# Five row tiles for z, an unrolled attention program, experts split once per batch, and VectorE's first maximum ahead of its last copy

## The chip, the cores and the metric

The kernel runs on one core of a Trainium2 chip. The metric is the device time of one execution in microseconds (us). Three runs of the kernel before took 2426.78, 2429.72 and 2431.78 us; the median is 2429.72 us.

## The reference

There are 16 graphs of 512 nodes with 512 features. Layer 0 picks one of four expert weights per graph, multiplies, aggregates over the adjacency, normalises per expert over all graphs (a batch norm, so layer 0 of all 16 graphs must be done before layer 1 of the first) and adds the result to x under a layer norm. Layer 1 is attention with 16 heads of 32 and a bias that is twice the adjacency, then a residual and a layer norm.

```python
top1 = argmax(x.mean(1) @ router_w + router_b)          # one expert per graph
out  = adj @ (x @ expert_w[top1])                       # layer 0
y    = relu(batch_norm_per_expert(out))                 # statistics over all graphs
x1   = layernorm(x + y)
q, k, v = x1 @ Wq.T, x1 @ Wk.T, x1 @ Wv.T               # 16 heads of 32
p    = softmax(q @ k.T * 512**-0.5 + 2 * adj)           # rows of zeros give p = 0
result = layernorm(x1 + (p @ v) @ Wo.T)
```

## The kernel before, in words

Every engine has its own program, and they meet only at semaphores. A matrix product in full precision is made of three fp32r products of a high part and a low part (PARTS), so each operand is split: ScalarE copies (rounds) the high part, VectorE subtracts it for the low part.

**Layer 0** is a loop over 16 graphs. PE makes z = adj-weighted x (`z_tiles`, 48 matmuls), then the expert product (`out_tile`, 48 matmuls). `score` and `pick` on VectorE choose the expert. Before the loop all four experts are split once into `w_exp` (ScalarE `expert_high`; the low parts are shared between GpSimd, L433, and VectorE, L1010); in each graph ScalarE copies the chosen expert's two parts into `w_sel` (`pick_expert` part 0 and 1). The four attention weights are split at the end of layer 0 (`weight_high`, `weight_low`), between the last statistics and the batch norm's chain.

**Layer 1** runs graph by graph, in 16 steps for each graph `b` (four groups of four heads, times four row tiles). In step `s` PE makes the scores of step `s+1` (L621; heads 0 to 2, then head 3, which reuses head 0's bank and so waits for head 0's maximum), one projection of 12 matmuls out of a table of SLOTS (L606: q, k, v for this or the next graph, o for the graph before), the transposes of the exponentials of step `s` (L652), and in every second step the product with v (L636). VectorE adds the bias and takes the row maximum (`bias_and_max`, L1177), ScalarE makes the exponential (L891), and the transposes are copied out by ScalarE (heads 0 to 2, in steps 3 to 6 also head 3) and by VectorE (`copy_probT` of head 3, L1191). In steps 8 and 9 (XT_EARLY) the slot's projection stands behind the transposes, and a transpose of the next graph's x1 (L586) stands in its place.

The tile **z** is one buffer of four row tiles with three uses in a row: the residual of graph b-1 (`add_residual`, `out_norm`, stored by GpSimd's `store_out` at L477 in steps 3, 4, 5 and 7), then x of graph b+1 (`load_x` at L485, issued by GpSimd in steps 4, 5, 6 and 8, each waiting until its tile's store has landed), turned into x1 by `add_y` (L1149, VectorE, steps 5 to 8), statistics, GpSimd's `layer_norm_rstd` and `x1_norm` (one step later), transposed by PE (tiles 0 to 3 in steps 8, 9, 9 and 10), and spilled to DRAM by SyncE in step 9 (`spill_x1`); in step 13 SyncE loads x1 of graph b back as the next residual (`load_x1`, 1 MB in one transfer). GpSimd's and SyncE's programs are queues: an entry that waits holds all behind it.

```python
X_LOADS = {s + 1: i for s, i in O_NORMED.items()}      # steps 4, 5, 6, 8
...
def iterations(eng, body):
    body(0, 0, True, False)
    with eng.Fori(0, B // 2 - 1) as i:
        body(i * 2 + 1, 1, False, False)
        body(i * 2 + 2, 0, False, False)
    body(B - 1, 1, False, True)
```

So graph 0 and graph 15 are straight code, and graphs 1 to 14 are seven passes of a loop whose body holds two graphs, with six jumps back.

Of the kernel before, what the change touches and what calls it, by code (L numbers as in the profile page):

```python
# [18 lines left out]
P = 128  # L19
# [8 lines left out]
NT = N // P  # L28
# [19 lines left out]
X_LOADS = {s + 1: i for s, i in O_NORMED.items()}  # L48
# [20 lines left out]
def copies_dve(b, s):  # L69

    return (STEPS - len(ACT_COPIES_3)) * b + s - sum(x < s for x in ACT_COPIES_3)

# [11 lines left out]
def gnn_program(nc, x, adj, adj_t, router_wt, router_b, expert_w, bn_gamma, bn_beta, WqT, WkT, WvT, WoT, out):  # L84
# [11 lines left out]
    with ExitStack() as ctx:  # L96
# [15 lines left out]
        minus_half = sb(ctx, "minus_half", [P, 16])  # L112

        with ExitStack() as l0:
            w_exp = [sb(l0, f"w_exp{p}", [P, E, NT, H], F32R) for p in range(2)]
            raw = [sb(l0, f"w_raw{i}", [P, NT, H]) for i in range(4)]
# [10 lines left out]
            x_rw = sb(l0, "x_rw", [P, 2, H])  # L128
# [24 lines left out]
        with ExitStack() as l1:  # L153
            wT = {m: [sb(l1, f"w{m}T{p}", [P, NT, H], F32R) for p in range(2)] for m in "kqvo"}

# [9 lines left out]
            z = sb(l1, "z", [P, NT, H])  # L165
# [21 lines left out]
        experts_hi = sem("experts_hi")  # L187
        experts_lo = sem("experts_lo")
        raw_in = [sem(f"raw_in{i}") for i in range(4)]
# [78 lines left out]
        z_bank, out_bank, onehot_bank, score_bank = bank[0:4], bank[4:6], bank[6], bank[7]  # L268

# [53 lines left out]
        def _(sp):  # L323
# [13 lines left out]
            for e in range(E):  # L337
                sp.dma_start(raw[e][:, :, :], expert_w[e].rearrange("(t p) n -> p t n", p=P)).then_inc(experts_in[e], 16)
# [74 lines left out]
            iterations(sp, batch)  # L413
# [5 lines left out]
        def _(pool):  # L419
# [55 lines left out]
            def store_out(b, t):  # L475
                wait_apart(pool, f_done, NT * b + t + 1)
                pool.dma_start(row_tile(out, b, t), z[:, t, :]).then_inc(out_stored[t], 16)  # L477
# [855 lines left out]
```

## Time and profile before

| | before |
|---|---|
| median of 3 runs | 2429.72 us |
| the profiled execution: its time, its span | 2437.01 us, 2435.4 us |
| PE busy | 2191.6 us (90%) |
| ScalarE, VectorE, GpSimd busy | 1614.9 us (66%), 1565.0 us (64%), 317.0 us (13%) |
| mean granted TensorE clock | 0.948 of full speed |
| data moved | 297.77 MB, mean 122 GB/s |

The span is the time from the first to the last instruction. PE's ends are modelled, so what it works is read from starts: the distance between the starts of two steps' first scores is the time of a step.
### The profile page before, as it was taken

To read this page: it belongs to the slowest core of one execution; us is meant where nothing else is said; L and a number is where in the kernel's file an instruction comes from. 1 tells how busy PE (TensorE), PEld (TensorE's weight loads), DVE (VectorE), ACT (ScalarE), POOL (GpSimd) and SP (SyncE) were. 2 spreads that over 40 slices of the span, in tenths; PEclk is the share of its full clock that TensorE was granted. 3 is DMA by queue.
4 is the path that set the end of the run, shared out by engine and by line. 5 is a ranking of instruction groups with operands and counts; after the bars stand their busy time and mean duration, and the time that the engine had idled before them with its cause. 6 is when DMAs were issued, how large, how long until landed. Compare 5 with 4: busy or idle time off the path is not lost.

```text
span 2435.4 us, 48543 instructions
## 1 busy us (share of the span) xinstructions
PE 2191.6 (90%) x14627; PEld 1737.5 (71%) x14627; DVE 1565.0 (64%) x3998; ACT 1614.9 (66%) x3529; POOL 317.0 (13%) x662
## 2 busy tenths in 40 slices
PE   5999996799898889888988898889899988989896
PEld 4888885577776677677766676777677766777774
DVE  6667766367666566656665657575757675757575
ACT  4554553578676668676766676677767776767675
POOL 2000001011111111101110202020202020202011
PEclk8999998899999999999999999999999998999999
DMA  6444342868585758575858586667667676666672
GB/s 240 140 155 152 123 139 104 113 95 154 96 148 94 133 95 149 99 133 104 141 103 138 106 134 110 123 106 137 106 123 121 114 131 110 120 108 123 111 107 55
DMA packets 147523, 297.77 MB, mean 122 GB/s; under 512 B 12978, under 2 KB 13010, under 8 KB 147154
## 3 DMA queue, kind: packets, MB, share of 16 engines
q1 hardware_dynamic: 135954, 256.96, 56.5%
q0 software_dynamic: 11328, 37.76, 5.9%
q8 instruction: 131, 2.15, 0.5%
q14 instruction: 110, 0.90, 0.2%
HBM read 110.12 MB, written 50.33 MB: 66 GB/s over the span
## 4 chain that ended last, share of the span: by engine, by line
PE 55%; issue 21%; DMA 14%; DVE 6%; ACT 1%; POOL 1%; SPq 0%; DVEq 0%; POOLq 0%; ACTq 0%
PE bank L606 22%; PE bank L652 15%; PE bank L636 8%; PE bank L621 7%; DMA z<-in_x_dram 6%; DMA out_dram<-z 4%; DMA adj_sb<-in_adj_dram 3%; DVE prob L1177 2%; PE bank L586 1%; DVE st_ln L1136 1%; PE bank L644 1%; DVE z L1149 1%; DMA qp<-stage_q 1%; ACT prob L891 1%; PE bank L578 0%
## 5 line engine op out<-in xcount | busy, mean ns | idle before, releaser
L1177 DVE CUSTOM_DVE_ANT_0 prob<-bank,adj_sb 128x512 f32<-128x512 f32 x1024 | 657.2, 685 | 140.5 <-PE bank L621 120.1
L891 ACT ACTIVATE prob<-prob,neg_max 128x512 f32<-128x512 f32 x1024 | 730.9, 722 | 14.7 <-DVE neg_max L1186 11.3
L771 ACT ACTIVATE probT<-bank 128x512 f32<-128x512 f32 x832 | 461.5, 593 | 361.5 <-PE bank L652 357.8
L652 PE MATMUL bank<-ident,prob 128*128 128x128 f32 x4096 | 565.4, 283 | 5.0 <-ACT probT L771 5.0
L652 PEld LDWEIGHTS bank<-ident,prob 128*128 128x128 f32 x4096 | 489.1, 145 | 107.9 <-issue 55.3
L621 PE MATMUL bank<-kp,qp 128*128 128x512 f32 x1024 | 359.4, 433 | 99.9 <-DVE row_max L1177 48.9
L1191 DVE COPY probT<-bank 128x512 f32<-128x512 f32 x192 | 131.9, 687 | 295.9 <-PE bank L652 249.7
L621 PEld LDWEIGHTS bank<-kp,qp 128*128 128x128 f32 x1024 | 180.8, 195 | 140.5 <-DVE row_max L1177 67.7
L636 PE MATMUL bank<-probT,v 128*32 128x256 f32 x4096 | 249.6, 384 | 0.5 <-issue 0.5
L606 PE MATMUL bank<-xT,wkT 128*128 128x512 f32 x768 | 211.5, 413 | 2.7 <-DVE z L1149 2.7
L606 PE MATMUL bank<-woT,oT 128*128 128x512 f32 x768 | 204.2, 402 | 0.0
L606 PE MATMUL bank<-wvT,xT 128*128 128x512 f32 x768 | 202.9, 407 | 1.2 <-ACT v L771 1.2
L891 ACT ACTIVATION_READ_ACCUMULATOR prob<-prob,neg_max 128x1 f32 x1024 | 203.6, 199 | 0.0
L606 PE MATMUL bank<-xT,wqT 128*128 128x512 f32 x768 | 201.6, 398 | 0.0
L526 PE MATMUL bank<-adjT,x_part 128*128 128x512 f32 x768 | 185.0, 397 | 13.9 <-DVE adjT L976 13.9
L636 PEld LDWEIGHTS bank<-probT,v 128*32 128x32 f32 x4096 | 120.9, 110 | 105.1 <-issue 40.0
L543 PE MATMUL bank<-zT,w_sel 128*128 128x512 f32 x768 | 179.7, 394 | 4.7 <-ACT w_sel L771 4.7
L526 PEld LDWEIGHTS bank<-adjT,x_part 128*128 128x128 f32 x768 | 145.4, 191 | 44.5 <-issue 13.8
L543 PEld LDWEIGHTS bank<-zT,w_sel 128*128 128x128 f32 x768 | 146.0, 190 | 35.8 <-ACT w_sel L771 5.1
L606 PEld LDWEIGHTS bank<-xT,wkT 128*128 128x128 f32 x768 | 146.3, 197 | 32.7 <-DVE z L1149 3.1
L606 PEld LDWEIGHTS bank<-wvT,xT 128*128 128x128 f32 x768 | 144.7, 196 | 29.8 <-ACT v L771 1.4
L606 PEld LDWEIGHTS bank<-woT,oT 128*128 128x128 f32 x768 | 140.9, 190 | 28.4 <-DVE oT L963 0.4
(114 smaller groups left out, 2140.4 us busy)
## 6 DMA issues: line engine op xcount, KB each, us to landing
kp<-stage_k SPq DMA_DIRECT2D x256, 256.0 KB, 6.6
qp<-stage_q SPq DMA_DIRECT2D x256, 256.0 KB, 7.9
x_raw<-in_x_dram SPq DMA_DIRECT2D x16, 1024.0 KB, 7.1
adj_raw<-in_adj_t_dram SPq DMA_DIRECT2D x16, 1024.0 KB, 9.2
outT_spill<-outT SPq DMA_DIRECT2D x16, 1024.0 KB, 5.3
v<-outT_spill SPq DMA_DIRECT2D x16, 1024.0 KB, 11.3
z<-in_x_dram POOLq DMA_DIRECT2D x64, 256.0 KB, 4.0
adj_sb<-in_adj_dram SPq DMA_DIRECT2D x64, 256.0 KB, 7.9
```

What stands on the lines that cost most here:

```text
L526: ins = mm(z_bank[i][:, :], x_part[a][:, mt, i * P:(i + 1) * P], adjT[c][:, mt, :], start=(mt == 0 and n == 0), stop=(mt == NT - 1 and n = ...
L543: ins = mm(ps[:, :], w_sel[a][:, ht, i * P:(i + 1) * P], zT[c][:, ht, :], start=(ht == 0 and n == 0), stop=(ht == NT - 1 and n == 2))
L586: ins = nc.tensor.transpose(ps[:, ht * P:(ht + 1) * P], z[:, t, ht * P:(ht + 1) * P], ident[:, :])
L606: ins = mm(ps[:, :], w, m, start=(t == 0 and n == 0), stop=(t == NT - 1 and n == 2))
L621: mm(s_bank[j][:, :], qp[:, g % 2, j, t * P:(t + 1) * P], kp[:, g % 2, j, :], start=True, stop=True).then_inc(s_ps, 1)
L636: ins = mm(pv_bank[j * HD:(j + 1) * HD, (t - 1) * P:(t + 1) * P], v[:, par, mt, c:c + HD], probT[:, j, mt, :], start=(mt == 0), stop=(mt = ...
L644: ins = nc.tensor.transpose(t_bank[0][:, t * P:(t + 1) * P], recip_wide[:, J * t:J * t + J, :].rearrange("p a d -> p (a d)"), ident[:, :])
L652: ins = nc.tensor.transpose(t_bank[j % 2][:, mt * P:(mt + 1) * P], prob[:, s % 2, j, mt * P:(mt + 1) * P], ident[:, :])
L771: return nc.scalar.activation(dst, src, ACT.Copy, scale=scale)
L891: nc.scalar.activation(prob[:, s % 2, j, :], prob[:, s % 2, j, :], ACT.Exp, scale=2.0, bias=neg_max[:, s % 2, j:j + 1], accum_out=row_sum[ ...
L1177: nc.vector.tensor_tensor_reduce(prob[:, s % 2, j, :], s_bank[j][:, :], adj_sb[:, t, :], 1.0, LOWEST, ALU.add, ALU.max, row_max[:, g % 2, ...
L1191: nc.vector.tensor_copy(probT[:, j, :, s % 2 * P:(s % 2 + 1) * P], by_block(t_bank[j % 2])).then_inc(pT_dve, 1)
```

## The change

Four things are changed at once.

1. z gets a fifth row tile, and the tiles are used in rotation (`x1_tile`, `residual_tile`). x of the next graph is now loaded in steps 2, 4, 5 and 6: tile 0 goes into the free tile and waits for no store of this graph, tile t waits for the store of tile t-1. The spill and the reload of x1 become four transfers of 256 KB each.
2. `iterations` writes out all 16 graphs; there is no loop in layer 1. Counts that came from registers are constants.
3. The experts stay in fp32. Per graph ScalarE copies the chosen one into `w_sel[0]` and VectorE subtracts for `w_sel[1]` (`sel_low`). The attention weights come in through one buffer, one by one, while layer 0 runs, and are split in its graphs 1 to 4, which are written out on ScalarE and VectorE. GpSimd subtracts nothing more.
4. In each attention step VectorE takes head 0's maximum ahead of the copy of head 3's transposes, then those of heads 1 and 2.

```diff
-X_LOADS = {s + 1: i for s, i in O_NORMED.items()}
+X_LOADS = {2: 0, 4: 1, 5: 2, 6: 3}
...
+def x1_tile(b, t):
+    return (NT * (2 * b - 2) + t) % (NT + 1)
+def residual_tile(b, t):
+    return (NT * (2 * b + 1) + t) % (NT + 1)
...
-            z = sb(l1, "z", [P, NT, H])
+            z = sb(l1, "z", [P, NT + 1, H])
...
-        def iterations(eng, body):
-            body(0, 0, True, False)
-            with eng.Fori(0, B // 2 - 1) as i:
-                body(i * 2 + 1, 1, False, False)
-                body(i * 2 + 2, 0, False, False)
-            body(B - 1, 1, False, True)
+        def iterations(body):
+            for b in range(B):
+                body(b, b % 2, b == 0, b == B - 1)
...
-                sp.dma_start(rows(x1_dram, b), z[:, :, :]).then_inc(x1_spilled, 16)
+                for t in range(NT):
+                    sp.dma_start(row_tile(x1_dram, b, t), z[:, x1_tile(b, t), :]).then_inc(x1_spilled, 16)
...
             def load_x1(b, last):
-                if last:
-                    for t in range(NT):
-                        wait_apart(sp, out_stored[t], 16 * b)
-                else:
-                    wait_apart(sp, x1_spilled, 16 * (b + 2))
-                    wait_apart(sp, xT_ps, NT * (b + 2))
-                sp.dma_start(z[:, :, :], rows(x1_dram, b)).then_inc(x1_back, 16)
+                sp.wait_ge(x1_spilled, 64 * (b + 1 if last else b + 2))
+                sp.wait_ge(xT_ps, NT * (b + 1 if last else b + 2))
+                for t in range(NT):
+                    if t == 0 or last:
+                        need(sp, out_stored[NT - 1 if t == 0 else t - 1], 16 * b)
+                    sp.dma_start(z[:, residual_tile(b, t), :], row_tile(x1_dram, b, t)).then_inc(x1_back, 16)
...
             def load_x(b, t, first):
-                if first and t == 0:
-                    wait_apart(pool, x1_spilled, 16)
-                    wait_apart(pool, xT_ps, NT)
-                if not first:
-                    wait_apart(pool, out_stored[t], 16 * (b - 1))
-                pool.dma_start(z[:, t, :], row_tile(x, b, t)).then_inc(x1_x_in[t], 16)
+                if t == 0:
+                    pool.wait_ge(x1_spilled, 64 * b)
+                    pool.wait_ge(xT_ps, NT * b)
+                else:
+                    need(pool, out_stored[t - 1], 16 * (b - 1))
+                pool.dma_start(z[:, x1_tile(b, t), :], row_tile(x, b, t)).then_inc(x1_x_in[t], 16)
...
-            for e, tiles in ((0, slice(0, NT)), (1, slice(0, NT)), (3, slice(NT // 2, NT))):
-                pool.wait_ge(experts_hi, e + 1)
-                nc.gpsimd.tensor_tensor(w_exp[1][:, e, tiles, :], raw[e][:, tiles, :], f32(w_exp[0][:, e, tiles, :]),
-                                        ALU.subtract).then_inc(experts_lo, 1)
-            pool.wait_ge(experts_lo, E + 1)
+            pool.wait_ge(outT_ps, NT)
             for i, w in enumerate((WkT, WqT, WvT, WoT)):
-                pool.dma_start(raw[i][:, :, :], w.rearrange("(t p) n -> p t n", p=P)).then_inc(raw_in[i], 16)
+                need(pool, w_lo, i)
+                pool.dma_start(w_raw[:, :, :], w.rearrange("(t p) n -> p t n", p=P)).then_inc(raw_in, 16)
...
             def z_and_expert(b):
                 z_high(b, 0)
-                pick_expert(b, 0)
-                z_high(b, 1)
-                pick_expert(b, 1)
-                z_high(b, 2)
-                z_high(b, 3)
+                pick_expert(b)
+                for t in range(1, NT):
+                    z_high(b, t)
...
+            def sel_low(b):
+                wait_apart(dve, route, 5 * b + 4)
+                no = dve.value_load(index8[0:1, 0:1], min_val=0, max_val=E - 1)
+                dve.wait_ge(sel_hi, b + 1)
+                tt(w_sel[1][:, :, :], expert[:, bass.ds(no, 1), :, :].rearrange("p o t n -> p (o t) n"),
+                   f32(w_sel[0][:, :, :]), ALU.subtract).then_inc(sel_lo, 1)
...
-                z_low(b + 1)
+                z_low(b + 1, (0,))
+                sel_low(b + 1)
+                z_low(b + 1, (1, 2, 3))
...
+            for b in range(1, 5):
+                batch0(b)
+                weight_low(b - 1)
+            with dve.Fori(5, B - 1) as b:
+                batch0(b)
...
+                    if ahead:
+                        bias_and_max(nb, ns, (0,))
                     if s > 0 and s - 1 not in ACT_COPIES_3:
                         copy_probT(b, s - 1, 3)
                     elif s == 0 and not first:
                         copy_probT(b - 1, STEPS - 1, 3)
                     if ahead:
-                        bias_and_max(nb, ns, (0, 1, 2))
+                        bias_and_max(nb, ns, (1, 2))
```

## Rows read from the trace of the kernel before

**Rows 1.** Waits of PE: engine, line, releaser, total us, times, longest us
```profile
PE bank L586 <- DVE z L1149: 72.7, 15, 6.0
PE bank L621 <- DVE row_max L1177: 48.9, 48, 2.2
PE bank L621 <- issue: 41.9, 6, 7.7
```

**Rows 2.** Timeline of PE, graph 5: start us, us, instruction, idle before
```profile
1064.05 1.64 PE L621 MATMUL bank<-kp,qp 128*128 128x512 f32 x3 [7.31 <-issue]
...
1074.19 0.94 PE L621 MATMUL bank<-kp,qp 128*128 128x512 f32 x3
...
1079.63 0.94 PE L621 MATMUL bank<-kp,qp 128*128 128x512 f32 x3
...
1120.11 0.95 PE L621 MATMUL bank<-kp,qp 128*128 128x512 f32 x3
...
1123.01 0.49 PE L621 MATMUL bank<-kp,qp 128*128 128x512 f32 x1 [1.08 <-DVE row_max L1177]
...
1130.42 0.84 PE L621 MATMUL bank<-kp,qp 128*128 128x512 f32 x3
1136.24 1.12 PE L586 MATMUL bank<-ident,z 128*128 128x128 f32 x4 [4.98 <-DVE z L1149]
1138.44 0.80 PE L621 MATMUL bank<-kp,qp 128*128 128x512 f32 x1 [1.08 <-DVE row_max L1177]
...
1146.37 0.84 PE L621 MATMUL bank<-kp,qp 128*128 128x512 f32 x3
...
1185.74 0.94 PE L621 MATMUL bank<-kp,qp 128*128 128x512 f32 x3
```

**Rows 3.** Timeline of PE: first scores of graphs 1 and 15, and of graph 15's step 1
```profile
564.88 0.94 PE L621 MATMUL bank<-kp,qp 128*128 128x512 f32 x3
...
2315.46 0.94 PE L621 MATMUL bank<-kp,qp 128*128 128x512 f32 x3
...
2323.35 0.94 PE L621 MATMUL bank<-kp,qp 128*128 128x512 f32 x3
```

**Rows 4.** Timeline of VectorE, graph 5, steps 8 and 9
```profile
1121.69 0.66 DVE L1191 COPY probT<-bank 128x512 f32<-128x512 f32 x1
1122.26 0.68 DVE L1177 CUSTOM_DVE_ANT_0 prob<-bank,adj_sb 128x512 f32<-128x512 f32 x1
...
1135.49 0.69 DVE L1149 TENSOR_TENSOR z<-bank,z 128x512 f32<-128x512 f32 x1 [8.26 <-DMA z<-in_x_dram]
```

**Rows 5.** Timeline of GpSimd, graph 5, steps 6 and 8
```profile
1114.45 0.62 POOL L485 DMA_DIRECT2D z<-in_x_dram  x1 [7.02 <-DMA out_dram<-z]
...
1127.48 0.63 POOL L485 DMA_DIRECT2D z<-in_x_dram  x1 [4.66 <-DMA out_dram<-z]
```

**Rows 6.** All loads of x at L485: issue to landing
```profile
DMA to landing us min/median/max: 2.7/4.9/9.7
```

**Rows 7.** One window of graph 5: window, length, busy us, granted clock, DMA share, GB/s
```profile
1136.00:1138.00 2.00, 1.12 (x4) 0.72 (x4) 1.86 (x5) 0.60 (x1) 0.54 (x2) 0.50 0.00 0
```

**Rows 8.** Timeline of VectorE, graph 6, step 1
```profile
1196.15 0.69 DVE L1177 CUSTOM_DVE_ANT_0 prob<-bank,adj_sb 128x512 f32<-128x512 f32 x1 [1.54 <-DMA adj_sb<-in_adj_dram]
```

**Rows 9.** Timeline of the start of layer 0
```profile
14.35 9.88 DVE L971 TENSOR_TENSOR x_sum<-x_sum,x_raw 128x512 f32<-128x512 f32 x2
...
42.36 13.93 PE L543 MATMUL bank<-zT,w_sel 128*128 128x512 f32 x48 [4.71 <-ACT w_sel L771]
...
49.34 1.42 DVE L971 TENSOR_TENSOR x_sum<-x_sum,x_raw 128x512 f32<-128x512 f32 x2
```

**Rows 10.** Timeline of a graph in the middle of layer 0
```profile
352.07 1.90 ACT L771 ACTIVATE w_sel<-w_exp 128x2048 fp32r x1
...
354.83 11.04 PE L543 MATMUL bank<-zT,w_sel 128*128 128x512 f32 x48
...
357.47 2.29 DVE L981 TENSOR_TENSOR x_part<-x_raw,x_part 128x2048 fp32r<-128x2048 f32 x1 [1.11 <-ACT x_part L771]
```

More of the change, by code:

```diff
@@ L112, in gnn_program @@
         minus_half = sb(ctx, "minus_half", [P, 16])
+        wT = {m: [sb(ctx, f"w{m}T{p}", [P, NT, H], F32R) for p in range(2)] for m in "kqvo"}
         with ExitStack() as l0:
-            w_exp = [sb(l0, f"w_exp{p}", [P, E, NT, H], F32R) for p in range(2)]
-            raw = [sb(l0, f"w_raw{i}", [P, NT, H]) for i in range(4)]
+            expert = sb(l0, "expert", [P, E, NT, H])
+            w_raw = sb(l0, "w_raw", [P, NT, H])
             w_sel = [sb(l0, f"w_sel{p}", [P, NT, H], F32R) for p in range(2)]
@@ L186, in gnn_program @@
         experts_in = [sem(f"experts_in{e}") for e in range(E)]
-        experts_hi = sem("experts_hi")
-        experts_lo = sem("experts_lo")
-        raw_in = [sem(f"raw_in{i}") for i in range(4)]
+        raw_in = sem("raw_in")
         adj_in = sem("adj_in")
@@ L268, in gnn_program @@
         z_bank, out_bank, onehot_bank, score_bank = bank[0:4], bank[4:6], bank[6], bank[7]
+        product_bank = bank[6:8]
         s_bank = (bank[0], bank[1], bank[2], bank[0])
@@ L411, in batch @@
                         load_x1(b, last)
-            iterations(sp, batch)
+            iterations(batch)
             for t in range(NT):
@@ L504, in batch @@
                         layer_norm_rstd(0, b + 1, Y_STEPS[s], y_mv, y_eps, y_rstd)
-            iterations(pool, batch)
+            iterations(batch)
             for t in range(NT):
@@ L781, in adjT_high, with pick_expert @@
                 copy(adjT[0][:, :, :], adj_raw[:, :, :]).then_inc(adjT_hi, 1)
-            def pick_expert(b, part):
-                if part == 0:
-                    wait_apart(act, route, 5 * b + 4)
-                    pick_expert.no = act.value_load(index8[0:1, 0:1], min_val=0, max_val=E - 1)
+            def pick_expert(b):
+                wait_apart(act, route, 5 * b + 4)
+                no = act.value_load(index8[0:1, 0:1], min_val=0, max_val=E - 1)
                 need(act, outT_ps, NT * b)
-                src = f32(w_exp[part][:, bass.ds(pick_expert.no, 1), :, :]).rearrange("p o t n -> p (o t) n")
-                copy(w_sel[part][:, :, :], src).then_inc(sel_lo if part else sel_hi, 1)
+                copy(w_sel[0][:, :, :],
+                     expert[:, bass.ds(no, 1), :, :].rearrange("p o t n -> p (o t) n")).then_inc(sel_hi, 1)
             def z_high(b, t):
@@ L950, in batch @@
                             relu_yT(b + 1, t, 1 - par)
-            iterations(act, batch)
+            iterations(batch)
             copy_recip(B - 1, G - 1)
@@ L1035, in _ @@
             sum_x(0)
-            z_low(0, (0,))
             dve.wait_ge(router_in, 16 * 2)
             score(0)
-            z_low(0, (1,))
+            z_low(0, (0,))
             pick(0)
-            expert_low(2, slice(0, NT))
-            z_low(0, (2,))
-            expert_low(3, slice(0, NT // 2))
+            z_low(0, (1, 2))
+            for e in range(E):
+                dve.wait_ge(experts_in[e], 16)
+            sel_low(0)
             z_low(0, (3,))
@@ L1089, in _ @@
             link(nc.vector.reciprocal(inv_cnt[:, :], inv_cnt[:, :]))
-            weight_low(0)
-            out_stats(B - 1, 0)
-            weight_low(1)
-            for i in range(1, NT):
+            for i in range(NT):
                 out_stats(B - 1, i)
@@ L1135, in norm_stats @@
                 dve.wait_ge(sum_sem, NT * b + t + 1)
-                nc.vector.bn_stats(st_ln[:, which, t % 2, :], z[:, t, :]).then_inc(st_sem, 1)
+                tile = (residual_tile if which else x1_tile)(b, t)
+                nc.vector.bn_stats(st_ln[:, which, t % 2, :], z[:, tile, :]).then_inc(st_sem, 1)
                 wait_apart(dve, st_sem, NT * b + t + 1)
@@ L1141, in normalise @@
                 dve.wait_ge(rstd_sem, NT * b + t + 1)
-                nc.vector.tensor_scalar(z[:, t, :], z[:, t, :], mv_ln[:, which, t % 2, 0:1],
+                tile = (residual_tile if which else x1_tile)(b, t)
+                nc.vector.tensor_scalar(z[:, tile, :], z[:, tile, :], mv_ln[:, which, t % 2, 0:1],
                                         rstd[:, which, t % 2, 0:1], ALU.subtract, ALU.mult).then_inc(done_sem, 1)
@@ L1148, in add_y @@
                 dve.wait_ge(y_ps, NT * b + t + 1)
-                tt(z[:, t, :], ps[:, :], z[:, t, :], ALU.add).then_inc(y_sum, 1)
+                tile = x1_tile(b, t)
+                tt(z[:, tile, :], ps[:, :], z[:, tile, :], ALU.add).then_inc(y_sum, 1)
             def x1_stats(b, t):
@@ L1213, in add_residual @@
             def add_residual(b, t, ps):
-                dve.wait_ge(x1_back, 16 * b + 16)
+                dve.wait_ge(x1_back, 64 * b + 64)
                 dve.wait_ge(dense_ps["o"], NT * b + t + 1)
-                tt(z[:, t, :], ps[:, :], z[:, t, :], ALU.add).then_inc(f_sum, 1)
+                tile = residual_tile(b, t)
+                tt(z[:, tile, :], ps[:, :], z[:, tile, :], ALU.add).then_inc(f_sum, 1)
             def out_stats1(b, t):
@@ L1284, in batch @@
                         xT_low(b + 1, XT_MIDDLE[s], xT_bank[XT_MIDDLE[s]])
-            iterations(dve, batch)
+            iterations(batch)
             copy_probT(B - 1, STEPS - 1, 3)
```

71 lines of the change are left out of this document (25 added, 46 removed).

## The prediction

> **What bounds the kernel now.** I read the page first: PE is busy 90% of the span and no other engine over 66%, so the question is what PE's other 10% are. The waits of PE answer it [rows 1]. Three things hold PE in layer 1: the transposes of x1 behind VectorE's addition of x (15 graphs, 72.7 us), head 3's scores behind head 0's maximum (48 times, 48.9 us), and six gaps that end with "issue", that is, with nothing that the profile shows (41.9 us). Six is the number of the loop's jumps back.
>
> Then the timeline of one graph [rows 2]. It starts at 1064.05 behind one of the six gaps, and the next graph starts at 1185.74 with no gap: 121.69 us. The reader is to see three steps that are longer than their work. Step 0 behind the jump takes 1074.19 - 1064.05 = 10.14 us, while the same step of graph 15, which has no jump before it, takes 2323.35 - 2315.46 = 7.89 us [rows 3]. Step 8 takes 1130.42 - 1120.11 = 10.31 us with 1.08 us of wait in it. Step 9 takes 1146.37 - 1130.42 = 15.95 us with waits of 4.98 and 1.08 us in it; and what is not wait is slow as well, since the granted clock is 0.50, the lower of the two levels, after PE has stood still [rows 7].
>
> Who is late in step 9? VectorE stands idle 8.26 us before its addition at 1135.49, for x's last tile [rows 4]. That tile was issued by GpSimd at 1127.48, after 4.66 us behind the store of the result that lay in the same rows of z [rows 5]. The tile before it was issued at 1114.45 and made VectorE wait for nothing. So the place of the stall is the chain store, load, addition for tile 3, in all 15 graphs that have a next one.
>
> **The change, part by part.** The sum is made against the profiled execution's 2437.01 us (span 2435.4); it lies 7.3 us above the median of the runs, which I take off at the end.
>
> *Five tiles.* Tile 3 of x is now issued in step 6, behind the store of tile 2: that is the place in GpSimd's queue where tile 2 was issued before, 1114.45 [rows 5]. VectorE is ready to add it at 1135.49 - 8.26 = 1127.23 [rows 4]. The transfers took 2.7 to 9.7 us from issue to landing [rows 6], so it lands by 1124.2 at the latest, 3.0 us before it is wanted. Tiles 0 to 2 each come a step or two sooner than before. GpSimd's waits in steps 4, 5 and 6 are for the same stores as before, so what is queued behind them (layer norms, softmax weights, the next store) does not come later, and the wait of step 8 is gone. SyncE issues six more transfers a graph, in steps 9 and 13; behind the three in step 13 stand the adjacency tiles, and the bytes are the same.
>
> What is step 9 then? Its floor is a step of the same kind, step 1 at 1079.63 - 1074.19 = 5.44 us [rows 2], plus two row tiles of x1 to transpose, four transposes each; four took 1.12 us at the lower clock [rows 2], so some 0.5 at the higher: 6.4 us. Its ceiling is what now lies outside the two waits, 15.95 - 4.98 - 1.08 = 9.89 us, at the lower clock for the most. I take 7.5, nearer the floor, because the clock stays up without the stall, and above it because in this step no projection stands between the transposes, so PE feels each copy of ScalarE and VectorE. Step 9: 15.95 - 7.5 = 8.45 us saved.
>
> *Head 0's maximum first.* At 1121.69 VectorE took the copy and at 1122.26 the maximum [rows 4], so the maximum comes 0.57 us sooner and PE's wait of 1.08 at 1123.01 shrinks to about 0.5. But in even steps the product with v stands right behind head 3's scores and needs that copy, which is now 0.6 us later. I count 0.35 us for step 8 (0 to 0.57), and in step 9 it is in the 7.5 already. Where PE's projection lies between (the other steps), head 0's maximum waits for nothing today and gains nothing; the copy's cover there is half that projection, six matmuls or 1.4 us by the 48 in 11.04 us of [rows 10], against a delay of one maximum, 0.68 us [rows 4]. In graph 0 and at the end of graph 15, where slots are empty, lie ten or so of the 48 waits of [rows 1]; they may lose up to the same 0.57 each.
>
> *Straight code.* Six gaps of 7 us go (41.9 us, [rows 1]), and behind each the slow step 0, 10.14 - 7.89 = 2.25 us [rows 2, 3]: for the graph looked at, 2.25. The graphs that are straight today, 0 and 15, have no wait that ends with "issue" of such a size, and in step 0 and after it they run at the same pace as the loop's, so I charge nothing for the longer code. There is a price behind it: before a graph that follows no jump, VectorE waits 1.54 us for the adjacency of step 2 [rows 8], which the jump's gap hides in every second graph. Now each graph has it. Bounds 0 and 1.54 on PE; I take 1.2.
>
> One graph: 121.69 - 2.25 (step 0) - 0.35 (step 8) - 8.45 (step 9) + 1.2 (adjacency) = 111.84 us. Graphs 1 to 14 took 2315.46 - 564.88 = 1750.6 us [rows 3], jumps included; they will take 14 x 111.84 = 1565.8. **Saved: 184.8 us.** Graph 0's own stall in step 9 and the empty steps of graphs 0 and 15, 0 to 8.45 and 0 to 5.7 by the prices above: I take 6 us.
>
> *Experts per graph.* At the start, VectorE's two sums took 9.88 us beside GpSimd's subtraction, and 1.42 us a graph later without it [rows 9]; the score, and PE's second tile behind it, wait for them: up to 8.5 us. Then PE waited 4.71 us for the chosen expert, behind four splits that are no longer made; one subtraction of 2.29 us stays. That is up to 2.4 more, less what the router's weights in DRAM hold back: 9 us taken, 0 to 10.9. In the steady part, the second copy of `w_sel` ended at 352.07 + 1.90 = 353.97, 0.86 us before PE used it [rows 10]. VectorE's subtraction takes 2.29 [rows 10] instead of 1.90, and starts at about the same time, right behind the first copy: 0.4 later, still ahead. I cost it at nothing; the cover is PE's last z tile, and 0.5 us of it are left. In graphs 1 to 4 a weight is split as well: ScalarE's copy of 1.90 us stands before its copies of x, adjacency and then `outT`, which frees a PSUM bank. Bounds 0 and 1.9 for each, as none of it or all of it reaches PE; I take 1.5, as the slack there is 0.86: -6 us. The batch norm's chain between the layers waits for the last graph's statistics either way, and I give it nothing. **Layer 0: 3 us saved** (-7 to 11).
>
> Sum: 184.8 + 6 + 3 = 194 us; 2437 - 194 = 2243 for a profiled execution, 7.3 less for a run: **2236 us**.
>
> A rule that speaks against the first part is in the Trainium skill, SBUF — State Buffer, section "SBUF: two separate sides": a transfer issued by GpSimd needs its descriptors written by that engine, and these are locked out while VectorE runs certain instructions on the port they share, so that the transfer seems blocked. The 9.88 us against 1.42 in [rows 9] show such a lock between the two engines' arithmetic; no row here shows one at a transfer of x. By that rule a denser VectorE would stretch stores and loads, which is the second rival's mechanism.
>
> **The rivals.**
>
> (a) *Nothing takes the stalls' place.* Step 9 at its floor of 6.4 (1.1 better), no adjacency wait (1.2), step 8 down by 0.57 (0.2): 14 x 2.5 = 35 us better, 2201; with layer 0 at its best, 11 instead of 3, 2193. For it: [rows 2] show every other step at PE's pace. Against it: the adjacency's wait of [rows 8].
>
> (b) *The stall of x stays in part.* From store to next load GpSimd was held 7.02 us at 1114.45 [rows 5]. If stores and loads stretch with a busier VectorE by more than the 3.0 us of slack, tile 3 is late again. If all of step 9's gain were lost, 14 x 8.45 = 118 us: 2354; half of it: 2295.
>
> (c) *Another engine becomes the bound.* ScalarE and VectorE have the same work in 112 us that they had in 125, and the transfers too. Each graph then costs some 3 to 5 us more, in many small waits: 14 x 4 = 56, 2292. Against it: steps 1 to 7 and 10 to 15 run without a wait today, with the same work behind them.
>
> (d) *Slower: the straight program starves.* If an engine's instructions arrive too late in straight code as they do after a jump, each such gap costs 7.0 + 2.25 = 9.2 us. It decides from 194 / 9.2 = 21 such gaps, three in every two graphs. Against it: graphs 0 and 15 are straight and have none.
>
> **How the numbers follow.** The forecast has 0.72, (a) 0.06, (b) 0.09, (c) 0.10, (d) 0.03. The range, 2190 to 2295, reaches from (a) to (c) and to half of (b); left out are the rest of (b), (d), and a part of the tails, below 2 in 10. The likeliest case's own range is 2205 to 2270. A measurement of this kernel tells about 0.2% from no change. Faster by more: 0.96, as all but (d) lie on that side; within 0.2%: 0.01; slower: 0.03.
>
> **What would show it.** Right, if the waits of PE have no line with "issue" beyond 1 us and the one for VectorE's addition of x nearly gone; if graphs follow at 110 to 114 us, step 9 at 7 to 8.5; if the granted clock in layer 1 is near 1.00; if PE's first expert product starts near 33 us instead of 42.36. Wrong, if VectorE still stands idle before L1149's successor for some 8 us (b), if PE's waits for ScalarE's copies or VectorE's maxima grow to 3 us a graph or more (c), or if "issue" gaps stand inside straight code (d).

## The result, and the profile after

The changed kernel takes 2264.27 us (median of four runs, 2263.1 to 2267.93); the kernel before took 2430.75 us beside it. The ratio is 0.932, 95% interval 0.9304 to 0.9336: faster by 6.8%, as forecast in direction and inside the range of 2190 to 2295, but 28 us above the 2236 predicted. The profiled execution took 2267.93 us (span 2266.1), so 169.3 us of the span are gone and not 194. (The remaining 4 us of the 28: a profiled execution lay 7.3 us above the median before, and 3.7 after.)

The page's first two parts after: busy time, then the span in 40 slices (PE's busy tenths and its granted clock in tenths, and what the DMA engines moved).

```profile
PE 2145.0 (95%) x14627; PEld 1694.4 (75%) x14627; DVE 1580.0 (70%) x4012; ACT 1571.3 (69%) x3509; POOL 300.4 (13%) x659
...
PE   6999997789999999999999999999999999999996
...
PEclk9999999799999999999999999999999999999999
```

PE does the same 14627 matmuls; its idle time fell from 10% to 5% of a shorter span. The waits of PE after, which answer to [rows 1] (engine, line, releaser, us in total, times, longest us):

```profile
PE bank L620 <- DVE row_max L1166: 33.8, 43, 2.7
...
PE bank L651 <- ACT probT L770: 9.0, 12, 2.3
...
PE bank L542 <- ACT outT L770: 5.2, 5, 1.1
PE bank L585 <- DVE z L1130: 2.1, 2, 1.3
```

The six "issue" gaps are gone and no other took their place. The x1 transposes waited 72.7 us for VectorE's addition of x and wait 2.1 now. The largest wait left is that for head 0's maximum: it fell only from 48.9 to 33.8 us, and its longest rose from 2.2 to 2.7. Behind a maximum that is late stands something on VectorE. The same view, for VectorE and ScalarE:

```profile
DVE prob L1166 <- DMA adj_sb<-in_adj_dram: 60.8, 19, 5.1
...
ACT v L844 <- DMA v<-outT_spill: 52.5, 14, 6.7
```

In the kernel before these two stood at 14.8 us (12 times) and 11.3 us (8 times). The adjacency tiles and the `outT` rows from which y is made are late now.

PE's timeline: the first scores of graphs 1 and 15 [rows 3], and between them graph 11 [rows 2] (graphs are counted from 0). x3 are the scores of heads 0 to 2, with which a step begins; x1 is head 3.

```profile
552.55 0.94 PE L620 MATMUL bank<-kp,qp 128*128 128x512 f32 x3
...
1690.74 0.94 PE L620 MATMUL bank<-kp,qp 128*128 128x512 f32 x3
...
1698.63 0.94 PE L620 MATMUL bank<-kp,qp 128*128 128x512 f32 x3
...
1704.07 0.94 PE L620 MATMUL bank<-kp,qp 128*128 128x512 f32 x3
...
1709.05 0.49 PE L620 MATMUL bank<-kp,qp 128*128 128x512 f32 x1 [2.68 <-DVE row_max L1166]
1709.74 2.67 PE L635 MATMUL bank<-probT,v 128*32 128x256 f32 x32 [0.20 <-DVE probT L1180]
...
1716.33 0.94 PE L620 MATMUL bank<-kp,qp 128*128 128x512 f32 x3
...
1759.46 0.84 PE L620 MATMUL bank<-kp,qp 128*128 128x512 f32 x3
...
1766.94 0.84 PE L620 MATMUL bank<-kp,qp 128*128 128x512 f32 x3
...
2145.54 0.94 PE L620 MATMUL bank<-kp,qp 128*128 128x512 f32 x3
```

Step 0 takes 7.89 us and step 9 takes 1766.94 - 1759.46 = 7.48 us, where it took 15.95. But step 2 takes 1716.33 - 1704.07 = 12.26 us, for the 7.43 of a step 2 that waits for nothing. It is the longest of the fourteen; they run from 8.15 to 12.26 us, with a mean of 10.30. Of its 4.83 us above 7.43, 2.88 are the two waits in the rows, and the other 1.95 are PE's work at the lower clock behind them, as the windows below show. Graphs 1 to 14 take (2145.54 - 552.55) / 14 = 113.79 us each; predicted were 111.84. That difference, 14 x 1.95 = 27 us, is more than the 25 us that the span's forecast missed by; layer 0 gave 4 us more than forecast and graphs 0 and 15 1 us less.

The same stretch in the other engines, in order: what SyncE sends, what GpSimd sends, who waits, and four windows (length, busy us of PE, PEld, DVE, ACT and POOL, granted clock, DMA share, GB/s).

```profile
1686.44 4.81 SPq L376 DMA_DIRECT2D kp<-stage_k  x4
1691.29 0.59 SPq L361 DMA_DIRECT2D adj_sb<-in_adj_dram  x1
1692.50 3.23 SPq L376 DMA_DIRECT2D qp<-stage_q  x4
1695.78 0.59 SPq L361 DMA_DIRECT2D adj_sb<-in_adj_dram  x1
1696.41 0.47 SPq L365 DMA_DIRECT2D v<-outT_spill  x1
```

```profile
1691.47 0.63 POOL L484 DMA_DIRECT2D z<-in_x_dram  x1
```

```profile
1708.30 0.69 DVE L1166 CUSTOM_DVE_ANT_0 prob<-bank,adj_sb 128x512 f32<-128x512 f32 x1 [5.08 <-DMA adj_sb<-in_adj_dram]
...
1712.40 0.81 ACT L844 ACTIVATE v<-v,bn_bias,bn_scale 128x512 f32<-128x512 f32 x1 [5.73 <-DMA v<-outT_spill]
```

```profile
1698.00:1702.00 4.00, 4.00 (x27) 3.52 (x26) 3.25 (x9) 3.92 (x11) 0.00 (x0) 1.00 1.07 122
1702.00:1706.00 4.00, 4.00 (x24) 3.36 (x22) 1.18 (x4) 3.50 (x10) 0.00 (x0) 1.00 1.08 132
1706.00:1710.00 4.00, 1.12 (x10) 0.41 (x12) 1.71 (x4) 0.66 (x2) 0.00 (x0) 1.00 0.95 303
1710.00:1714.00 4.00, 4.00 (x41) 2.78 (x33) 3.07 (x10) 1.31 (x2) 0.64 (x2) 0.60 0.91 141
```

Adjacency tile 3 is issued at 1695.78, behind two packs of 1 MB each (a pack moves the split k or q rows of a group of heads from their stage into `kp` or `qp`, from SBUF to SBUF, in four transfers of 256 KB), and VectorE takes it at 1708.30. The 1 MB of `outT` comes behind the tile, and ScalarE, with step 3's exponentials behind its relu, stands until 1712.40. Meanwhile the engines move 122 to 132 GB/s at full share: they are taken up, not idle. PE stands still for most of the third window and runs at a granted clock of 0.60 in the fourth: after standing still it has most of that window at 0.50, the lower of the two levels (1.2 of 2.4 GHz).

Layer 0: the sum of x, the first expert product [rows 9], and one of the expert products of graphs 1 to 4.

```profile
13.68 1.42 DVE L952 TENSOR_TENSOR x_sum<-x_sum,x_raw 128x512 f32<-128x512 f32 x2
...
30.82 5.52 PE L542 MATMUL bank<-zT,w_sel 128*128 128x512 f32 x16 [2.74 <-DVE w_sel L995]
...
84.50 5.74 PE L542 MATMUL bank<-zT,w_sel 128*128 128x512 f32 x24 [1.14 <-ACT outT L770]
```

The sums take 1.42 us in the first graph too, where they took 9.88, and the product starts 11.5 us sooner. The new price is the last row: 1.14 us of wait, four times, and 0.69 once.

### The profile page after: what moved, and what is told of

Its sections match the earlier page's. It is cut to its first block, busy times and chain, and to the rows that moved or that the text cites. A ratio compares the mean times of both kernels' runs of the same rounds, so it can differ in the third digit from the quotient of the medians.

```text
span 2266.1 us, 42446 instructions
## 1 busy us (share of the span) xinstructions
PE 2145.0 (95%) x14627; PEld 1694.4 (75%) x14627; DVE 1580.0 (70%) x4012; ACT 1571.3 (69%) x3509; POOL 300.4 (13%) x659
## 4 chain that ended last, share of the span: by engine, by line
PE 62%; issue 13%; DVE 12%; DMA 9%; ACT 2%; SPq 1%; POOL 0%; DVEq 0%; ACTq 0%; POOLq 0%
PE bank L605 24%; PE bank L651 15%; PE bank L635 9%; PE bank L620 7%; DMA adj_sb<-in_adj_dram 6%; DVE prob L1166 6%; PE bank L525 2%; DMA v<-outT_spill 2%; DVE probT L1180 2%; PE bank L542 2%; PE bank L577 1%; SPq L376 1%; PE bank L643 1%; DVE z L1130 1%; DVE st_ln L1123 1%
## 5 line engine op out<-in xcount | busy, mean ns | idle before, releaser
L1166 DVE CUSTOM_DVE_ANT_0 prob<-bank,adj_sb 128x512 f32<-128x512 f32 x1024 | 670.6, 686 | 434.7 <-PE bank L620 373.9
L651 PEld LDWEIGHTS bank<-ident,prob 128*128 128x128 f32 x4096 | 465.9, 141 | 120.4 <-issue 52.8
L651 PE MATMUL bank<-ident,prob 128*128 128x128 f32 x4096 | 544.5, 276 | 10.4 <-ACT probT L770 9.0
L620 PE MATMUL bank<-kp,qp 128*128 128x512 f32 x1024 | 350.5, 424 | 44.0 <-DVE row_max L1166 33.8
L635 PEld LDWEIGHTS bank<-probT,v 128*32 128x32 f32 x4096 | 129.1, 111 | 106.2 <-issue 47.1
L605 PE MATMUL bank<-xT,wkT 128*128 128x512 f32 x768 | 202.9, 400 | 0.0
L605 PEld LDWEIGHTS bank<-xT,wkT 128*128 128x128 f32 x768 | 140.5, 189 | 27.4
L605 PEld LDWEIGHTS bank<-xT,wqT 128*128 128x128 f32 x768 | 139.6, 188 | 27.1
```

The costliest lines, as they stand in the source:

```text
L605: ins = mm(ps[:, :], w, m, start=(t == 0 and n == 0), stop=(t == NT - 1 and n == 2))
L620: mm(s_bank[j][:, :], qp[:, g % 2, j, t * P:(t + 1) * P], kp[:, g % 2, j, :], start=True, stop=True).then_inc(s_ps, 1)
L635: ins = mm(pv_bank[j * HD:(j + 1) * HD, (t - 1) * P:(t + 1) * P], v[:, par, mt, c:c + HD], probT[:, j, mt, :], start=(mt == 0), stop=(mt = ...
L651: ins = nc.tensor.transpose(t_bank[j % 2][:, mt * P:(mt + 1) * P], prob[:, s % 2, j, mt * P:(mt + 1) * P], ident[:, :])
L1166: nc.vector.tensor_tensor_reduce(prob[:, s % 2, j, :], s_bank[j][:, :], adj_sb[:, t, :], 1.0, LOWEST, ALU.add, ALU.max, row_max[:, g % 2, ...
```

## The experiments

Each kernel starts from the changed one unless its text says otherwise. The table gives, for each, the mean length in us of a step over graphs 1 to 14 (difference of the first scores of one step and the next), the mean of a graph, and the time of the runs. A step 1 without waits is 5.44, a step 2 7.43, a step 4 7.89 and a step 5 5.91.

```
                       step 1  step 2  step 4  step 5  step 8  step 9   graph    time
kernel before            6.32    7.53    7.99    5.97   10.30   15.81  125.04  2430.75
changed kernel           5.55   10.30    8.03    5.91    9.94    7.52  113.79  2264.27
straight code alone      5.91    9.11    7.89    5.91   10.20   15.54  121.13  2377.57
four tiles               5.92    8.79    8.02    5.91    9.93   15.41  120.51  2363.94
copy first               6.07    9.75    7.90    5.91   10.19    6.97  113.38  2259.42
adjacency first          5.44    8.95    7.98    5.91    9.93    7.53  112.56  2253.16
reload early             5.44   10.45    7.99    5.91    9.94    7.53  113.93  2267.90
both of these            5.44    9.34    7.90    5.91    9.94    7.52  113.01  2260.85
reload a quarter         5.44   10.32    7.99    5.91    9.94    7.52  113.70  2269.64
x tile 0 later           5.81    8.79    8.01    5.91    9.94    7.52  112.63  2252.04
adj. first, relu later   5.44    7.43    8.08    6.43    9.93    7.52  111.39  2235.54
four edits               5.44    7.43    7.89    6.41   10.19    6.97  110.85  2220.43
relu by step 3           5.44    7.43    8.22    5.91   10.20    6.95  110.68  2217.52
five edits               5.44    7.43    7.89    5.91   10.19    6.95  110.34  2213.21
```

**What are the parts worth?** Straight code alone, put into the kernel before:

```diff
-            body(0, 0, True, False)
-            with eng.Fori(0, B // 2 - 1) as i:
-                body(i * 2 + 1, 1, False, False)
-                body(i * 2 + 2, 0, False, False)
-            body(B - 1, 1, False, True)
+            for b in range(B):
+                body(b, b % 2, b == 0, b == B - 1)
```

> The kernel before with its 16 iterations written out and nothing else (part 2 alone). Theory 1 (the parts are worth what their terms say, one by one): six jumps of 6.98 us and 2.25 us at the low clock each are 55.4 us less, and seven more turns of the kind that has no jump lose some 2.05 us each for the adjacency tiles and the y rows, so 2375 to 2390 us; the stall of the x rows stays at about 8.5 us in each graph. Theory 2 (the x rows' landing is tied to the transfers and not to TensorE's steps, so that it takes back what the jumps gave): the x stall grows to 10 to 12 us in a graph and the time is 2400 to 2430 us.

Measured: 2377.57 us, ratio 0.978 (0.9762 to 0.9798). Its span of 2378.4 is 57 us below the 2435.4 of before. The time is in theory 1's range. The jumps' 55 us come back, and VectorE's stalls for x are no longer than they were (132.5 us in the kernel before):

```profile
DVE z L1146 <- DMA z<-in_x_dram: 123.7, 16, 9.6
...
ACT v L860 <- DMA v<-outT_spill: 50.1, 14, 5.5
...
DVE prob L1174 <- DMA adj_sb<-in_adj_dram: 23.7, 18, 2.9
```

The other two lines are the news: here, with four tiles and a graph of 121 us, the waits at the turn, from one graph to the next, have grown already. Steps 1 and 2 are 5.91 + 9.11 - 12.87 = 2.15 us over their work, for 0.98 in the kernel before, where the gaps of the six jumps stand ahead of six of the fourteen turns.

Four tiles in the changed kernel:

```diff
-X_LOADS = {2: 0, 4: 1, 5: 2, 6: 3}
+X_LOADS = {s + 1: i for s, i in O_NORMED.items()}
 def x1_tile(b, t):
-    return (NT * (2 * b - 2) + t) % (NT + 1)
+    return t
 def residual_tile(b, t):
-    return (NT * (2 * b + 1) + t) % (NT + 1)
+    return t
...
-            z = sb(l1, "z", [P, NT + 1, H])
+            z = sb(l1, "z", [P, NT, H])
```

> The changed kernel with part 1 undone: four z row tiles, x loaded in the steps of the kernel before, spill and reload in one transfer each. Theory 1 (the fifth tile is worth the 8.45 us by which step 9 fell): 14 times 8.45 us is 118 us, so 2370 to 2395 us. Theory 2 (in straight code without the stalls of the turn the x rows land later still against TensorE's steps): the stall is 10 us and more in a graph and the time 2400 us or more. If the stall needed the loop to exist, the time would stay under 2330 us.

Measured: 2363.94 us, ratio 0.972 (0.9699 to 0.9742), a little below theory 1's range, by the mechanism of theory 1. The waits:

```profile
DVE z L1138 <- DMA z<-in_x_dram: 122.5, 17, 9.4
...
DVE prob L1166 <- DMA adj_sb<-in_adj_dram: 50.7, 20, 3.8
...
ACT v L844 <- DMA v<-outT_spill: 38.0, 15, 6.0
```

So the fifth tile is worth 2363.94 - 2264.27 = 99.7 us, and its two sides can be read from the table: step 9 gains 15.41 - 7.52 = 7.89 us, and steps 1 and 2 lose (5.55 + 10.30) - (5.92 + 8.79) = 1.14 us. Fourteen times the difference is 94.5 us; the rest is graph 0's own step 9.

The fourth part undone, so that the copy of the last transposes stands ahead of the first maximum as before:

```diff
-                    if ahead:
-                        bias_and_max(nb, ns, (0,))
...
-                        bias_and_max(nb, ns, (1, 2))
+                        bias_and_max(nb, ns, (0, 1, 2))
```

> The changed kernel with VectorE's old order: the copy of head 3's transposes first, then the maxima of heads 0, 1 and 2. By the prediction's terms the new order is worth 0.35 us in step 8 and up to 0.5 in step 9 of 15 graphs and some 0.2 to 0.5 in ten empty steps: this kernel is 8 to 15 us slower, 2272 to 2279. Theory 2 (the new order is what makes the late adjacency dear): this kernel is faster, up to 40 us: 2225 to 2255.

Measured: 2259.42 us (2254.22 to 2262.26), ratio 0.9278 (0.9259 to 0.9296). It is not slower but about 5 us faster, little but with intervals that do not meet, and the expectation had the wrong sign. Theory 2 is not needed for it: steps 1 and 2 together are as long as before (15.82 us beside 15.85). The table shows what changed: step 8 gives back 0.25 us, but step 9 gains 0.55. Step 9 of graph 11 on VectorE and PE, of the changed kernel (it starts at 1759.46, above):

```profile
1760.03 0.69 DVE L1166 CUSTOM_DVE_ANT_0 prob<-bank,adj_sb 128x512 f32<-128x512 f32 x1 [1.84 <-PE bank L620]
...
1760.64 0.69 DVE L1180 COPY probT<-bank 128x512 f32<-128x512 f32 x1
...
1763.27 0.69 DVE L944 TENSOR_TENSOR xT<-bank,xT 128x512 fp32r<-128x512 f32 x1
...
1764.10 3.00 PE L605 MATMUL bank<-wvT,xT 128*128 128x512 f32 x12 [0.27 <-DVE xT L944]
```

The same step of the kernel with four edits (below), which has the old order:

```profile
1717.84 0.66 DVE L1181 COPY probT<-bank 128x512 f32<-128x512 f32 x1
...
1719.52 0.85 PE L620 MATMUL bank<-kp,qp 128*128 128x512 f32 x3
1720.09 0.69 DVE L1167 CUSTOM_DVE_ANT_0 prob<-bank,adj_sb 128x512 f32<-128x512 f32 x1 [1.58 <-PE bank L620]
...
1722.73 0.68 DVE L945 TENSOR_TENSOR xT<-bank,xT 128x512 fp32r<-128x512 f32 x1
...
1723.65 3.01 PE L605 MATMUL bank<-wvT,xT 128*128 128x512 f32 x12
```

The maximum comes 0.57 us after the scores in both. With the maximum first, VectorE idles 1.84 us for it and does the copy afterwards; the low part of `xT` then comes 3.81 us into the step where it came 3.21, and PE's v projection, which needs it, 4.64 us where it came 4.13. In the old order the copy was done at 1717.84, before the step began, while VectorE had nothing else to do.

**What holds step 2?** First theory: queue order. The adjacency tiles go out behind the packs, and the reload of x1 in front of the packs.

```diff
                 for s in range(STEPS):
+                    if s >= 12 and not last:
+                        load_adj(b + 1, s - 12, True)
                     kind, i, rel = SLOTS[s]
...
-                    if s >= 12 and not last:
-                        load_adj(b + 1, s - 12, True)
```

> The changed kernel, with SyncE issuing the next graph's adjacency tiles ahead of the packs of the same step (steps 12 to 15). In the changed kernel step 2 of graphs 1 to 14 takes 10.3 us on average, 2.9 us over its work. Theory 1 (the transfers at a graph's turn are queued too late: adjacency tile 3 behind 1 MB of packs, and the transfer for y behind all of it): VectorE's 60.8 us of waits for the adjacency go, ScalarE's 52.5 us for y stay, and about half of the step-2 loss comes back: near 2247 us. Theory 2 (VectorE's new order, the copy held behind head 0's maximum, makes the wait cost more): the adjacency lands early, so the same half or more comes back. Theory 3 (x1's spill and reload in four parts each slow the queue): no change, 2264.

Measured: 2253.16 us (2247.22 to 2258.37), ratio 0.9261 (0.9236 to 0.9286). The wait for the adjacency is gone altogether, and yet step 2 keeps 8.95 us. ScalarE's wait for the `outT` rows stays, and PE now waits for the copies that stand behind it on ScalarE (9.0 us in the changed kernel):

```profile
ACT v L844 <- DMA v<-outT_spill: 50.9, 15, 6.7
```

```profile
PE bank L651 <- ACT probT L770: 22.2, 16, 3.9
```

The reload alone, in step 11 in place of 13:

```diff
+                    if s == 11:
+                        load_x1(b, last)
...
-                    if s == 13:
-                        load_x1(b, last)
```

> The changed kernel, with the reload of x1 (1 MB) issued at the head of step 11, where the DMA engines stand idle, instead of in step 13, in front of the packs and the adjacency. Theory 1: 1 MB is some 4 us of DMA time out of the crowded stretch, so adjacency tile 3 and the transfer for y land some 4 us sooner, step 2 comes near 7.6 us, and the time near 2228 us. Theory 2: as theory 1 for the part that the adjacency causes. Theory 3: the four parts are as slow in step 11, SyncE's packs of step 11 are held behind them, 2264 or more.

Measured: 2267.90 us (2265.97 to 2269.33): no different from the changed kernel. This half of the theory falls. Both edits together:

> Both moves of the two kernels beside this one: reload of x1 in step 11, adjacency tiles ahead of the packs. Theory 1: no wait for the adjacency or y is left at the turn, step 2 at 7.5 us, near 2224 us, a few us better than the better of the two alone. Theory 3: 2264.

Measured: 2260.85 us (2254.16 to 2264.17), ratio 0.9286 (0.9263 to 0.9309), no better than the adjacency alone, and far from the 2224 of theory 1.

Is it the reload's bytes, then, wherever it stands?

```diff
-                    sp.dma_start(z[:, residual_tile(b, t), :], row_tile(x1_dram, b, t)).then_inc(x1_back, 16)
+                    sp.dma_start(z[:, residual_tile(b, t), 0:P], row_tile(x1_dram, b, t)[:, 0:P]).then_inc(x1_back, 16)
```

> The changed kernel with the reload of x1 cut to its first 128 columns (four transfers as before, with a quarter of the bytes; the other columns of the residual are left as they lie, so this part of the result is left out). Theory 1 (the loads of the turn come late because of the bytes that all queues have to move in the 25 us before): 0.75 MB at some 130 to 250 GB/s are 3 to 6 us of the engines' time, so the waits for the adjacency tile and the y rows fall by most of that, step 2 goes from 10.30 us to 7.5 to 8.5 us, and the time to 2228 to 2240 us. Theory 2 (it is the number of transfers and their order in SyncE's queue): step 2 stays above 9.8 us and the time above 2255 us.

Measured: 2269.64 us (2267.36 to 2273.40). Step 2 stays at 10.32, so theory 1 falls; that the time lies where theory 2 put it does not show theory 2's cause. One window of this kernel, just behind the missing bytes (its graph 11 starts at 1690.78, 0.04 us from that of the changed kernel):

```profile
1686.00:1690.00 4.00, 4.00 (x24) 3.33 (x23) 3.95 (x12) 2.91 (x8) 0.68 (x3) 1.00 0.65 107
```

The engines now have a hole at 1686 to 1690 (share 0.65, where the changed kernel has 1.08) and are full again afterwards (1.08 from 1690 to 1698): the packs, the tile and the `outT` rows go out at the same times as before, 1686.48 to 1696.46, since they wait for PE, ScalarE and VectorE and not for the reload. Bytes ahead of that hole cost nothing; what is left to compete with the adjacency and `outT` is what is sent after it.

One such transfer is new: x's tile 0. In the changed kernel it goes out at 1691.47, between the packs. One number moves it behind them:

```diff
-X_LOADS = {2: 0, 4: 1, 5: 2, 6: 3}
+X_LOADS = {3: 0, 4: 1, 5: 2, 6: 3}
```

> The changed kernel with one number changed: x's tile 0 goes out in step 3 and not in step 2, which in GpSimd's queue is behind the wait for a layer norm, some 22 us later. In the changed kernel it goes out 0.7 us into a graph (with four tiles it goes out in step 4 or later), so that its 256 KB share the engines with two packs, the last adjacency tile and the y rows, in a stretch that moves some 130 GB/s. Theory 1 (these 256 KB are what the fifth tile gives back at the turn): the loads of the turn land 2 us sooner, step 2 falls from 10.30 us to 8.6 to 9.4 us, near the 8.79 us with four tiles, and the time to 2242 to 2254 us. Theory 2 (the turn is longer because the graph as a whole is 7 us shorter): step 2 stays above 9.9 us and the time above 2258 us.

Measured: 2252.04 us (2248.77 to 2254.07), ratio 0.9261 (0.9231 to 0.9291). In graph 11, which starts at 1683.11 here, GpSimd's issue and the two waits:

```profile
1705.10 0.63 POOL L484 DMA_DIRECT2D z<-in_x_dram  x1
```

```profile
DVE prob L1166 <- DMA adj_sb<-in_adj_dram: 52.3, 21, 3.7
...
ACT v L844 <- DMA v<-outT_spill: 36.9, 14, 5.8
```

Theory 1 holds: steps 1 and 2 come to 5.81 + 8.79 us, those of four tiles (5.92 + 8.79), and the graph is 1.16 us shorter. The 256 KB of x in this place are what the fifth tile gave back. It is not the spill and the reload in four parts: they are in four parts here too, and in one in the kernel with four tiles, and steps 1 and 2 are as long in both to 0.11 us.

And ScalarE's place in it: with the adjacency first, the relu of the `outT` rows one step later as well.

```diff
-RELU_STEPS = {1: (0,), 2: (1, 2), 3: (3,)}
+RELU_STEPS = {2: (0,), 3: (1, 2), 4: (3,)}
```

> The adjacency tiles issued ahead of the packs, and the relu of the y rows taken one step later (steps 2, 3, 3 and 4 in place of 1, 2, 2 and 3). Theory 1 (what is left of step 2 with the adjacency tiles first is ScalarE standing in front of the y rows' transfer with exponentials behind it): step 2 falls from 8.95 us to 7.4 to 7.8, a graph from 112.56 to about 111.2 us, and the time from 2253 to 2230 to 2238 us. Theory 2 (the rest of step 2 is VectorE's work in that step): step 2 stays at 8.5 to 9 us and the time at 2248 to 2256 us.

Measured: 2235.54 us (2233.32 to 2236.94), ratio 0.92 (0.9184 to 0.9216). Step 2 is at its work, 7.43 us, and neither transfer appears among the waits. Its price is 0.5 us in step 5, where PE's y transposes now wait for the last relu:

```profile
PE bank L577 <- ACT v L844: 20.7, 16, 14.9
```

Of these 16 waits the one of 14.9 us stands in the changed kernel as well, alone; the other 15 make 5.8 us. The later relu without the other edit was not run.

**A faster version.** To the two edits of the last run come the old order on VectorE, and in layer 0 the high part of a weight behind ScalarE's copies of `outT`:

```diff
                 copy_outT(b)
+                if weight is not None:
+                    weight_high(weight)
                 z_and_expert(b + 1)
...
             for b in range(1, 5):
-                batch0(b)
-                weight_high(b - 1)
+                batch0(b, b - 1)
```

> The run before this one, with the copy of the last transposes ahead of the first head's maximum again, and with the high part of a layer 1 weight made behind ScalarE's copies of outT and not behind the expert's product. Theory 1 (the terms add): some 5 us less for the order on VectorE and some 4.5 us less for four stalls of 1.14 us in front of the outT product of layer 0, so 2220 to 2230 us, and layer 1 starts at about 437 us. Theory 2 (the order on VectorE was worth something only while the late transfers held VectorE): 2228 to 2240 us.

Measured: 2220.43 us (2219.11 to 2222.86), ratio 0.9139 (0.9122 to 0.9156). The wait for `outT` in layer 0 falls from 5.2 us to this, and layer 1's first scores come at 435.93 us for 441.49:

```profile
PE bank L542 <- ACT outT L770: 0.7, 1, 0.7
```

The last tile's relu in step 3 instead of 4 (`RELU_STEPS = {2: (0,), 3: (1, 2, 3)}`):

> All four of the edits, with the last tile's relu of y in step 3 and not in step 4. Theory 1 (step 5 is 0.5 us longer there because TensorE's y transposes wait for the relu of the end of step 4): step 5 goes from 6.41 back to 5.9 us, 14 times 0.5 is 7 us, so 2212 to 2216 us. Theory 2 (the relu put into step 3, an odd and short step, makes ScalarE late there, or the y rows land too late for it): 2218 to 2226 us.

Measured: 2217.52 us (2215.43 to 2219.58), between the theories and within the noise of the run before it: step 5 came back to 5.91, but step 4 went to 8.22. So two and two, with x's tile 0 in step 3 (`RELU_STEPS = {2: (0, 1), 3: (2, 3)}` and `X_LOADS = {3: 0, 4: 1, 5: 2, 6: 3}`):

> The four edits of the run that had them all, x's tile 0 in step 3, and the relus of y two and two in steps 2 and 3. Theory 1 (with three relus in step 3 ScalarE was late in step 4, 8.22 us for 7.89; two and two leave neither step 4 nor step 5 longer than its work): a graph takes 110.3 us, some 4 us less in all than with one and three, so 2211 to 2216 us. Theory 2 (the y rows land too late for two relus at the end of step 2, or step 4 stays as it is): 2217 to 2224 us.

Measured: 2213.21 us (2212.44 to 2217.16), ratio 0.9111 (0.9081 to 0.9141). Every step from 0 to 7 is at its work, and a graph takes 110.34 us. This is 51 us below the changed kernel; against the run before it the intervals overlap. PE's waits for VectorE's maxima and ScalarE's copies are down to

```profile
PE bank L620 <- DVE row_max L1167: 21.8, 26, 1.0
...
PE bank L651 <- ACT probT L770: 5.0, 9, 1.8
```

## Why the prediction was right, and where it was off

**Five tiles.** Right in place and size: step 9 was put at 7.5 us and is 7.52; undone in straight code it is 15.41. x's tile 3 is no longer waited for. The rule weighed there (the Trainium skill, SBUF — State Buffer, "SBUF: two separate sides") is that VectorE can lock out the descriptors of GpSimd's transfers. The trace shows no sign of it: x's loads take 2.7 to 11.3 us to land, median 3.5, beside 4.9 in [rows 6], with VectorE busy 70% of the span and not 64%, and the ones above 8.1 us are all loads of tile 0. But the sentence that tiles 0 to 2 "each come a step or two sooner" was passed over as free. Tile 0 came so much sooner that it fell among the packs, which costs 1.14 us a graph by the table, 16 us in all; moved away by itself, it gave 12 us.

**Straight code.** Right: no "issue" gap is left, step 0 is 7.89 us, and done alone it gives 52 us (2429.35 to 2377.57), near the 55 of its two terms. But that sum has parts that cancel. In the two profiled executions, over graphs 1 to 14, steps 15 and 0, where the gaps and the slow steps stood, give 57.4 us, steps 1 and 2 take 16.4 back, and steps 3 to 14 give 13.7, of which 5.9 stand in one step of graph 14. The forecast has no term for these 13.7, and no run shows what made them.

**The adjacency, the step that failed.** The term was 1.2 us a graph, "Bounds 0 and 1.54"; steps 1 and 2 cost 2.98 us over their work, 1.78 more. It is the forecast's own mechanism, mis-sized, in three ways. The upper bound came from one turn, and in the kernel before the second graphs of the seven passes, which follow no jump, lost 0.0 to 4.1 us in step 1, 1.8 on average (first scores to first scores, less 5.44): one row was not the mean, and the bound was none. The transfer queued next, the 1 MB of `outT`, was not priced at all, although it is as late: with the adjacency first, it alone holds step 2 at 8.95 us. And the fifth tile's first load joined the queue. The sizes: with four tiles steps 1 and 2 are 1.84 us over their work, near that average of before, and tile 0 adds the other 1.14. With the adjacency first and the relu later nothing of the 2.98 is left, and the graph takes 111.39 us, 0.5 of it the new wait in step 5; without its adjacency term the forecast's sum was 110.64. The other terms of a graph were thus right together, to some 0.3 us.

**The maximum first.** Counted at 0.35 us gained in step 8, with step 9's share "in the 7.5 already". Step 8 gained 0.25 and step 9 lost 0.55. What was missed is that the copy, moved behind the maximum, is followed on VectorE by the `xT` part for which PE's next projection waits.

**Layer 0.** Predicted 3 us saved, measured 448.29 - 441.49 = 6.8. The first expert product comes at 30.82, where "near 33" was expected, 42.36 - 30.82 = 11.5 us sooner: the gain at the start was counted at 9, with a bound of 10.9. The four weights cost 1.14 us each on PE, for the 1.5 taken.

**The whole.** Predicted: 184.8 + 6 + 3 = 194 us. Measured: 14 x (125.04 - 113.79) = 157.5 in graphs 1 to 14, 6.8 in layer 0, and the remaining 5 in graphs 0 and 15: 169.3.

**The rivals.** Rival (c), another engine as the bound by many small waits, is not what happened: the loss stands in one step and goes when transfers are put in another order, with VectorE and ScalarE doing the same work in 110.34 us. Rival (a)'s condition, nothing in the stalls' place, was met only by the last kernels, which take 2213 to 2236 us. Neither (b) nor (d) shows: VectorE has no wait for x left, and PE none that ends with "issue".

What stays open: why some turns are late and others are not. In the kernel before a turn without a jump lost anything from 0.0 to 4.1 us in step 1, in the changed kernel step 2 takes from 8.15 to 12.26 us, and the runs tell only which transfers are involved.

## What to carry to other kernels

When a change takes a stall or a gap away, list the transfers that landed under its cover, and price each by the mean over all turns that have no such cover, not by one row. A load that is set free to go earlier is not free: look at what the DMA engines carry at the moment at which it will go out, and hold it back if it isn't wanted until later. An instruction moved behind another costs what is queued behind it on its own engine, so follow the queue as far as the next instruction that the bounding engine waits for.

## What the hardware showed that was not expected

- Moves from SBUF to SBUF of 1 MB as packs hold all the DMA engines at a share of 1.07 to 1.08 while only 122 to 132 GB/s go through; in the window from 1706 to 1710, with the packs through and DRAM transfers left, the same engines move 303 GB/s at a share of 0.95. An adjacency tile of 256 KB behind two packs needed 12.5 us from its issue to its use.
- Bytes are free or dear by the moment: three quarters of a 1 MB reload that goes out 17 us before the late transfers, taken away, changed nothing (2269.64 us beside 2264.27), while 256 KB moved by 21 us out of the packs' way gave 12 us.
